# Softmax rows divided by their sums ahead of the transposes, in place of a transposed table of reciprocals

**Trace summary.** One profiled execution on the slowest core, in us unless ns is written; L12 is line 12 of the kernel. 1 busy time (PEld: TensorE's weight loads), 2 busy tenths in 40 slices (PEclk: granted clock), 3 DMA queues, 4 the chain that ended last, 5 costly groups with the idle time before them and its releaser, 6 DMA issues.

```text
span 1355.2 us, 25471 instructions; the slowest of 8 cores (1343.3 to 1355.2 us)
## 1 busy us (share of the span) xinstructions
PE 1249.7 (92%) x8190; PEld 994.2 (73%) x8190; DVE 951.6 (70%) x2350; ACT 985.6 (73%) x2461; POOL 131.1 (10%) x147
## 2 busy tenths in 40 slices
PE   8998898999999979999999999889999999988997
PEld 4767676777778867767777787667777778876776
DVE  6687888777544788897675367898876644557844
ACT  4655788878765779888787566888878874757864
POOL 2343000000002220000000022100000001220002
PEclk8786899999999999999999999999999999998998
DMA  4002211101001231110010013221101001121101
GB/s 129 2 1 72 63 42 48 28 14 34 9 19 56 71 90 42 44 44 23 19 29 9 26 55 92 63 55 45 27 21 24 24 13 37 54 78 37 44 15 28
DMA packets 35650, 55.08 MB, mean 41 GB/s; under 512 B 7616, under 2 KB 16832, under 8 KB 35008
## 3 DMA queue, kind: packets, MB, share of 16 engines
q1 hardware_dynamic: 35520, 53.44, 14.7%
HBM read 32.05 MB, written 0.13 MB: 24 GB/s over the span
## 4 chain that ended last, share of the span: by engine, by line
PE 62%; issue 14%; DVE 13%; ACT 8%; DMA 1%; POOL 1%; SPq 0%; ACTq 0%; DVEq 0%; POOLq 0%
PE ps_o L2139 13%; PE ps_t L2114 10%; PE ps_s L2095 7%; PE ps_s L2096 6%; PE ps_t L2177 5%; PE ps_s L1978 3%; PE ps_s L1980 3%; PE ps_s L1979 3%; ACT arena L1190 3%; DVE ps_s L1666 2%; PE ps_o L2058 2%; DVE arena L712 1%; DVE arena L1638 1%; DVE qs L1653 1%; PE ps_t L1928 1%
## 5 line engine op out<-in xcount | busy, mean ns | idle before, releaser
L1666 DVE CUSTOM_DVE_ANT_0 ps_s<-ps_s,masks 128x1024 f32<-128x1024 f32 (+7 forms) x416 | 321.0, 783 | 96.0 <-PE ps_s L2096 94.8
L1167 ACT ACTIVATE arena<-ps_t 128x512 f32<-128x512 f32 (+3 forms) x624 | 295.2, 517 | 106.5 <-PE ps_t L2114 105.9
L1190 ACT ACTIVATE arena<-ps_s,negmax 128x1024 f32<-128x1024 f32 (+7 forms) x416 | 322.4, 775 | 37.5 <-DVE negmax L1666 34.2
L2114 PE MATMUL ps_t<-ident,arena 128*128 128x128 f32 x1920 | 283.5, 276 | 10.7 <-ACT arena L1167 4.2
L2114 PEld LDWEIGHTS ps_t<-ident,arena 128*128 128x128 f32 x1920 | 223.1, 141 | 54.2 <-issue 32.8
L2095 PE MATMUL ps_s<-k_hi,qs 128*128 128x512 f32 (+2 forms) x624 | 243.6, 394 | 20.0 <-ACT arena L1190 18.4
L2139 PE MATMUL ps_o<-arena 128*64 128x256 f32 x1920 | 231.7, 386 | 5.5 <-issue 5.3
L2096 PE MATMUL ps_s<-k_lo,qs 128*128 128x512 f32 (+2 forms) x624 | 214.4, 353 | 0.0
L2139 PEld LDWEIGHTS ps_o<-arena 128*64 128x64 f32 x1920 | 131.9, 137 | 78.1 <-issue 23.4
L2095 PEld LDWEIGHTS ps_s<-k_hi,qs 128*128 128x128 f32 x624 | 119.3, 191 | 66.0 <-issue 47.8
L1703 DVE TENSOR_TENSOR arena<-arena,ps_s 128x512 f32<-128x512 f32 (+1 forms) x112 | 72.4, 648 | 94.8 <-ACT arena L1204 90.6
(11 more groups left out here) (261 smaller groups left out, 1794.4 us busy)
## 6 DMA issues: line engine op xcount, KB each, us to landing
arena<-arena SPq DMA_DIRECT2D x316, 64.0 KB, 2.0
arena<-w_gate_up SPq DMA_DIRECT2D x56, 256.0 KB, 2.6
wqkv<-w_attn SPq DMA_DIRECT2D x28, 192.0 KB, 2.4
arena<-w_down SPq DMA_DIRECT2D x4, 1024.0 KB, 6.6
wo<-w_o SPq DMA_DIRECT2D x28, 128.0 KB, 2.1
wlay<-w_layer SPq DMA_DIRECT2D x4, 133.0 KB, 4.8
hT<-u_feat SPq DMA_DIRECT2D x2, 256.0 KB, 4.0
x<-u_tok SPq DMA_DIRECT2D x1, 512.0 KB, 6.3
```

Of the source, the lines that this page charges most:

```text
L1167: act.activation(prob_t[:, quad, p, hh, k0:k1, :], ps_t[:, ch % 2, 0:(k1 - k0) * P].rearrange("p (k n) -> p k n", n=P), ACT.Copy).then_inc ...
L1190: act.activation(prob[:, n % R_PROB, 0:w], scores_of(n, 0, w), ACT.Exp, scale=-1.0, bias=negmax[:, n % R_ROW:n % R_ROW + 1], accum_out=row ...
L1666: dve.tensor_tensor_reduce(out=scores_of(n, 0, w), in0=scores_of(n, 0, w), in1=mask, scale=1.0, scalar=3e38, op0=ALU.add, op1=ALU.min, acc ...
L2114: ins = pe.transpose(ps_t[:, ch % 2, k % CT * P:(k % CT + 1) * P], prob[:, n % R_PROB, k * P:(k + 1) * P], ident[:, :])
```

**Timings so far.**

- median of 3 runs: 1350.16 us (1349.85 to 1353.48)
- profiled execution, its time and its span: 1356.91 us, 1355.2 us
- PE busy: 1249.7 us (92%)
- DVE busy: 951.6 us (70%), 2350 instructions
- ACT busy: 985.6 us (73%), 2461 instructions
- POOL busy: 131.1 us (10%)
- chain that ended last: PE 62%, issue 14%, DVE 13%, ACT 8%

**Reference program.**

```python
L, H, NH, NKV, HD, FF, E, K = (4, 128, 16, 4, 64, 256, 8, 2)   # sequence 1024, batch 2
for l in range(L):
    res = x
    h = _rms(x, ln1_w[l])
    # _attention
    scores = jnp.einsum('bhqd,bhkd->bhqk', q, k) / jnp.sqrt(jnp.asarray(HD, x.dtype))
    scores = scores + causal_bias
    attn = jax.nn.softmax(scores, axis=-1)
    out = jnp.einsum('bhqk,bhkd->bhqd', attn, v)
    out = out.transpose(0, 2, 1, 3).reshape(b, s, NH * HD)
    x = jnp.clip(res + out @ wo, -100.0, 100.0)
    res = x
    h = _rms(x, ln2_w[l])
    h = _moe(h, wr[l], wg[l], wu[l], wd[l])
    x = jnp.clip(res + h, -100.0, 100.0)
```

**Patch.** VectorE now handles two units at a time, one slot after the second of them: it takes the reciprocals of their two row sums and multiplies both rows of probabilities (128 x nk·128, f32, in SBUF) by them in place. The transposes wait for that and not for the exponential. The spread table, its two transposes and its copy go, and with them the multiplication of the output on VectorE. The output of the quad is now copied by ScalarE from PSUM to `o_t`. The product with the values waits for that copy of the quad two before.

```diff
-            def spread_out(j):
-                act.wait_ge(s_rt, j + 1)
-                if j >= 2:
-                    act.wait_ge(s_oe, j - 1)
-                act.activation(r_out[:, j % 2, :, :], head_rows(j), ACT.Copy).then_inc(s_rw, 1)
+            def quad_out(n):
+                j = n // 4
+                ring, col = out_of(n) % 2, UNITS[n][3] % CT * P
+                act.wait_ge(s_pv, j + 1)
+                if out_of(n) >= 2:
+                    act.wait_ge(s_side, SIDE[list(WO)[out_of(n) - 2]] + 1)
+                act.activation(o_t[:, ring, :, col:col + P], head_rows(j), ACT.Copy).then_inc(s_oe, 1)
...
-                u = main_at(k - LAG_SPREAD, "unit")
+                u = main_at(k - LAG_O, "unit")
                 if u and UNIT[u] % 4 == 3:
-                    spread_out(UNIT[u] // 4)
+                    quad_out(UNIT[u])
...
-            def row_recips(j):
-                dve.wait_ge(s_e, 4 * j + 4)
-                col = 4 * j % R_ROW
-                if j >= 1:
-                    dve.wait_ge(s_rt, j)
-                dve.reciprocal(rrow[:, 0:4], rowsum[:, col:col + 4]).then_inc(s_r, 1)
-                dve.wait_ge(s_r, j + 1)
-                dve.tensor_copy(r_wide[:, :].rearrange("p (h d) -> p h d", d=HD),
-                                rrow[:, 0:4].unsqueeze(2).to_broadcast([P, 4, HD])).then_inc(s_w, 1)
-            def quad_out(n):
...
-                dve.tensor_tensor(o_t[:, ring, :, col:col + P],
-                                  head_rows(j), r_out[:, j % 2, :, :], ALU.mult).then_inc(s_oe, 1)
+            def divide_rows(n):
+                dve.wait_ge(s_e, n + 1)
+                if n >= 3:
+                    dve.wait_ge(s_norm, n - 1)
+                dve.reciprocal(rrow[:, n % 4 - 1:n % 4 + 1], rowsum[:, n % R_ROW - 1:n % R_ROW + 1]).then_inc(s_r, 1)
+                dve.wait_ge(s_r, (n + 1) // 2)
+                for m in (n - 1, n):
+                    w = UNITS[m][6] * P
+                    dve.tensor_scalar(prob[:, m % R_PROB, 0:w], prob[:, m % R_PROB, 0:w], rrow[:, m % 4:m % 4 + 1], None,
+                                      ALU.mult).then_inc(s_norm, 1)
...
-                u = main_at(k - LAG_O, "unit")
-                if u and UNIT[u] % 4 == 3:
-                    quad_out(UNIT[u])
...
                 u = main_at(k - LAG_RECIP, "unit")
-                if u and UNIT[u] % 4 == 3:
-                    row_recips(UNIT[u] // 4)
+                if u and UNIT[u] % 2 == 1:
+                    divide_rows(UNIT[u])
...
             def transposes(n):
-                pe.wait_ge(s_e, n + 1)
+                pe.wait_ge(s_norm, n + 1)
...
-            def spread(j):
-                pe.wait_ge(s_w, j + 1)
-                if j >= 1:
-                    pe.wait_ge(s_oe, j)
-                else:
-                    pe.wait_ge(s_orot, len(PIECES))
-                for p in range(2):
-                    ins = pe.transpose(head_rows(j)[:, p, :], r_wide[:, p * P:(p + 1) * P],
-                                       ident[:, :])
-                ins.then_inc(s_rt, 1)
...
             def times_values(n):
                 pe.wait_ge(s_ev, last_chunk(n) + 1)
-                pe.wait_ge(s_rw, j + 1)
+                if j >= 2:
+                    pe.wait_ge(s_oe, j - 1)
+                else:
+                    pe.wait_ge(s_orot, len(PIECES))
```

More of the change, by code:

```diff
@@ L49 @@
 R_PROB, R_STAGE = 4, 3
-LAG_RECIP, LAG_T, LAG_SPREAD, LAG_PV, LAG_O, LAG_DOWN = 1, 3, 3, 5, 6, 2
+LAG_RECIP, LAG_T, LAG_PV, LAG_O, LAG_DOWN = 1, 3, 5, 6, 2
 QUADS = [
@@ L403, in build @@
         bn = sb("bn", [P, 2, 6])
-        r_wide = sb("r_wide", [P, 2 * P])
-        r_out = sb("r_out", [P, 2, 2, P])
         R_ROW = 32
@@ L650, in build @@
         s_r = sem("s_r")
-        s_w = sem("s_w")
-        s_rt = sem("s_rt")
-        s_rw = sem("s_rw")
+        s_norm = sem("s_norm")
         s_t = sem("s_t")
@@ L2192, in _ @@
                     transposes(UNIT[u])
-                u = main_at(k - LAG_SPREAD, "unit")
-                if u and UNIT[u] % 4 == 3:
-                    spread(UNIT[u] // 4)
                 u = main_at(k - LAG_PV, "unit")
```

**Forecast.** VectorE was to become the bound of each first half, with late maxima costing the second halves 0 to 6 us. About +11 us for each of three layers and little in the last gave 1385 us, range 1340 to 1430 us.

**Outcome.** The kernel now needs 6.5% more time.

The changed kernel takes 1442.39 us in the median of 10 runs, the kernel before 1350.44 us in the same comparison. The ratio is 1.065, with a 95% interval of 1.0627 to 1.0672: about 88 us slower. The profiled run took 1436.24 us.

A forecast was written before the change was run, and what follows sets the result against it.

The forecast's parts named there:

- the engine it named for the first half of each layer: First half of a layer: VectorE, at 115 of 115 us, becomes what bounds it.
- the size of the cost of VectorE's new work: First half of a layer: 6 to 12 us more, from VectorE's 16 us of added work and in-order waits.
- the 8 us that it took off each second half: Second half of a layer: 8 us of TensorE's work taken off, set against 13 us from late maxima.
- the last layer: Attention of the short last layer: little added time, beside about +11 us for each of three layers.
- up to 52: TensorE in attention: two transposes per quad, 40.6 us, and 11.0 us waiting for VectorE go, at most 52 us.
- That window: First half of layer 1, taken as 115 us with VectorE busy 99.2 us and TensorE 101.7 us.
- the forecast's step that the added work would first fill VectorE's idle time: First half of a layer: 16 us more VectorE work brings it to 115 of 115 us; stage grows 6 to 12 us.
- two divisions in one piece: Second half: about 1.4 us with reciprocals against 0.94 us idle; maxima 0.4 us late once in two units, 13 us per layer.
- The cost of the instructions: VectorE's 416 row multiplications: 213 ns plus 67 ns per key tile, 217 us in all; reciprocals about 37 us.

**Why the prediction was wrong.**

The forecast was 1385 us, 35 us slower, in a range of 1340 to 1430 us; the kernel became 88 us slower (ratio 1.065, 1.0627 to 1.0672). The direction was right, and so was the engine it named for the first half of each layer, VectorE; the steps that failed are the size of the cost of VectorE's new work (put at 6 to 12 us per first half, measured 16), the new wait of TensorE ahead of the transposes (no term, about 27 us), the 8 us that it took off each second half (nothing was won there), and the last layer ("little", measured 15 us).

**The main cause is the extra work in VectorE's in-order list.** With the same 416 multiplications and 208 reciprocals made, but written to a scratch tile that nobody waits for, the kernel took 1411 to 1416 us; without any division it took 1337 to 1343 us. In ratios to the kernel before that is 1.045 and 0.986: some 80 us, give or take 12, for 201.5 + 33.8 us of new VectorE work. The exponentials then wait 70.2 us for the row maxima in place of 18.5. Not all of this is the mere amount: with the second division of each pair made one slot later, and still nobody waiting, the kernel was 15 us faster (ratio 1.034).

**The new wait ahead of the transposes is the second part, about 27 us.** It is what is left between the kernel in which nobody waits (1.045) and the changed one (1.065), 18 to 36 us by the intervals. A second experiment moved the transposes one slot later; there the divisions cost 68 us in place of 106, which makes the wait worth 38 us. The trace shows 98.4 us of it on TensorE, far above its worth: with the transposes one slot later it fell to 17.1 us, while the scores' wait for the exponentials rose from 18.3 to 48.8 us and that of the exponentials for the maxima from 26.8 to 71.8 us. The forecast had no term for this wait; it asked only what the divisions do to the next maximum.

**The removals gave 19 us, not up to 52.** The forecast counted TensorE's 40.6 us of transposes and 11.0 us of waits, and set 8 us of it against the loss in each second half. Without the division and without the table the kernel took 0.986 of the time before. Its second halves took 507.1 us in place of 505.3: nothing was won there, though TensorE was busy 97% of that stage. The 40.6 us were the transposes' own row; as they overlap with their neighbours, TensorE's busy time fell by 22 us only, in a second half by 2.5 us and not 8. There even this came back as a wait, 7.2 us in place of 4.2, of the scores for the exponential that frees their banks; that this loop of scores, maximum and exponential sets the stage's pace fits the trace, and no run tested it. The whole gain, 17 us, came in the first halves.

So the parts are: +80 for the work, +27 for the wait, -19 for the removals. They are differences along one chain of kernels, so that they add up to 88 us by construction; the split between work and wait is good to about 10 us.

**First halves: right bound, wrong size.** The forecast added 16 us of work to a stage in which VectorE was busy 99.2 of 115 us, called that just full, and took 6 to 12 us per layer. That window was not the stage; cut at its own borders the stage took 96 us and VectorE was busy 84% of it before and 86% of 112 us after. The stages grew by as much as the work, 48.5 us over three layers, 16 us each. So the forecast's step that the added work would first fill VectorE's idle time was wrong: in an in-order list that time stands between waits for the others. It is not lost for good, though: with one division per slot and nobody waiting VectorE was busy 92% of that stage. A small part of the growth is TensorE's clock: the changed kernel's cores with 0.98 in the first half of layer 2 took 110 to 111 us, those with 0.93 took 114.5 to 115.4, and the kernel before had 1.00. From these rows I estimate 5 of the 48.5 us.

**Second halves: right on the sign, wrong on the mechanism.** Forecast was 0 to 6 us net per layer, because two divisions in one piece delay every second maximum by 0.4 us, 13 us in all, less 8 us taken from TensorE. It was 7 us (505.3 to 527.0 over three), with nothing taken off. In the kernel in which nobody waits, one division per slot in place of two in every second left the stage at 174.6 us against 175.0, so the piece does not count; with divisions of 2 columns, and waited for, the second halves took 510.7 us, so the amount of work does. Why 41 us more of VectorE work (105.6 of 169 us busy without the division, 146.4 of 175 with it) cost just 6 us per layer, and not none, was not taken apart.

**The last layer was put at "little" and cost 15 us** (81.9 to 97.1). It has only 32 units, but in between stand side pieces as in a first half: VectorE was busy 63.8 of 82 us in it before, and 77.8 of 97 us after. TensorE's granted clock in it fell from 0.98 to 0.92 in the median of the cores, so a part of the 15 us may be the clock's; no run separates it.

**The cost of the instructions was right.** Estimated were 213 ns plus 67 ns per key tile for one, 0.52 us in the mean and 217 us in all; the forecast named no row for the two terms. The profile has 527 ns in the mean and 201.5 us busy, less than 416 times the mean because neighbours overlap, and 33.8 us of reciprocals where 37 were expected. A division of 1024 columns takes 751 ns and one of 128 takes 284 ns, 67 ns per 128 columns, while products of two tensors in SBUF take 425 ns for 256 columns and 686 ns for 512, 131 ns per 128 columns. The Trainium skill, "VectorE: DVE Perf Modes", section "The perf-mode tier table", has f32 `tensor_scalar` from SBUF at twice the rate of `tensor_tensor`. The trace agrees: 67 against 131 ns per 128 columns. The rate was not the trouble: the division reads 1920 key tiles, where the old way touched 104 outputs of 128x256.

**What to carry to other kernels.**

Moving a row scaling ahead of a transposition multiplies the elements touched (here from 104 x 256 columns to 1920 x 128), and an engine that is busy 84% of a stage of in-order lists may have no room left at the places where the new work stands: test such a move by doing the new work off to the side, and by leaving it out. A busy share of 97% on one engine does not mean that taking work off it saves that time: the row of a group counts time that overlaps with its neighbours (40.6 us in the row, 22 us off the busy time), and a wait elsewhere can take back the rest. The waiting time in front of a new dependency overstates its worth: 98 us of waits were worth 27 us by one experiment and 38 by another.

**What the runs showed that was not expected.**

- A TENSOR_SCALAR with a scalar from SBUF takes 226 ns for 2 columns and 284 ns for 128: in the units of nk 1 to 4 cutting the columns to 2 saved about two fifths of a division's time only.
- TensorE's granted clock in the first halves fell where the engine idled more: in that of layer 1 from 1.00 to 0.97 when its busy time went from 84.90 of 96 us to 83.90 of 112. In the second half of layer 1 it stayed at 0.99 to 1.00. Busy time was not all there was to it: in one execution of the kernel without a division two cores had 0.98 and six 0.85 in the first half of layer 0, all with the same program.
- The later transposes are not free in themselves: without a division, the kernel with its transposes 4 slots behind the scores in place of 3 took 1.001 in place of 0.986 of the time before.
